# Masked attention in a decoder layer: row scores of two units taken together, and all remainders of the probabilities made on GpSimd

### Which function is being tuned?

```python
scores = jnp.einsum('bhqd,bhkd->bhqk', qh, kh) * scale
scores = jnp.where(mask == 0, jnp.float32(-1000000000.0), scores)
probs = jax.nn.softmax(scores, axis=-1)
atten = jnp.einsum('bhqk,bhkd->bhqd', probs, vh)
return atten.transpose(0, 2, 1, 3).reshape(b, n, c)
...
x = _layernorm(x + _L0_xattn_ref(x, ctx_1024, ctx_1024, mask_Bx1xSxS2_ik1), axis=-1)
```

### What does the change do?

In the masked attention the row scores of units t+19 and t+20 are made together in every odd step t, and unit 19's ahead of the first step. GpSimd makes the remainders of all units, in pairs; VectorE makes none. VectorE's `gather` (the sum of the two parts of a finished head's output) comes after the maxima of its step and no longer before them. The values product of a head's first unit is made in the step of its second. The self-attention keeps its order.

```diff
-        def on_vector(u):
-
-            return not causal and u % UH == 4
-
...
         def lows_of(u):
 
             j, b = spot(u)
-            if on_vector(u) or not causal and u % PAIR == 0 and not on_vector(u + 1):
-                return None
-            if not causal and u % PAIR == 1 and not on_vector(u - 1):
-                return j, 0, b + width(u)
+            if not causal:
+                return (j, 0, b + width(u)) if u % PAIR == 1 else None
             return j, b, b + width(u)
...
+        def values_at(t):
+
+            k = t % UH
+            if causal or k > 1:
+                return (t,)
+            return (t - 1, t) if k == 1 else ()
+
+        def rows_at(t):
+
+            if causal:
+                return (t + SLEAD,)
+            return (t + SLEAD, t + SLEAD + 1) if t % 2 else ()
...
-                    if on_vector(u):
-                        pe.wait_ge(lo_v, i * LV + lows_by(u, True))
-                    else:
-                        pe.wait_ge(lo_g, i * LG + lows_by(u, False))
+                    pe.wait_ge(lo_g, i * LG + lows_by(u))
...
+                    if not causal:
+                        ahead(0, SLEAD, False)
 
                 def step(i, t, last):
-                    ahead(i, t + SLEAD, last)
+                    for u in rows_at(t):
+                        ahead(i, u, last)
                     late_max(i, t + ELEAD, last)
                     if within(last, t + ELEAD):
                         key_scores(i, t + ELEAD)
-                    values(i, t)
+                    for u in values_at(t):
+                        values(i, u)
...
-                def low(i, u):
-                    n, at, kt = keys_of(u)
-                    if not on_vector(u):
-                        return
-                    dve.wait_ge(expd, i * CS + chunks_by(u) + 2)
-                    j, b = spot(u)
-                    q = slice(b, b + width(u))
-                    nc.vector.tensor_tensor(plo[j][:, q], p32[j][:, q], high_of(u), ALU.subtract).then_inc(lo_v, 1)
-
...
                 def step(i, t, last):
                     n = to_finish(i, t, 0)
-                    if n is not None:
+                    if n is not None and causal:
                         gather(i, n)
                     ahead(i, t + SLEAD, last)
-                    if within(last, t + ELEAD - 3):
-                        low(i, t + ELEAD - 3)
+                    if n is not None and not causal:
+                        gather(i, n)
```

More of the change, by code:

```diff
@@ L652, in attention_phase @@
         expd = sem("expd")
-        lo_v, lo_g = sem("lo_v"), sem("lo_g")
+        lo_g = sem("lo_g")
         pv_done = sem("pv_done")
@@ L793, in lows_of, with lows_by @@
             j, b = spot(u)
-            if on_vector(u) or not causal and u % PAIR == 0 and not on_vector(u + 1):
-                return None
-            if not causal and u % PAIR == 1 and not on_vector(u - 1):
-                return j, 0, b + width(u)
+            if not causal:
+                return (j, 0, b + width(u)) if u % PAIR == 1 else None
             return j, b, b + width(u)
-        def lows_by(u, vector):
-            if vector:
-                return sum(on_vector(m) for m in range(u + 1))
+        def lows_by(u):
             return sum(lows_of(m) is not None for m in range(u + 1)) + (lows_of(u) is None)
-        LV, LG = lows_by(HB * UH - 1, True), sum(lows_of(m) is not None for m in range(HB * UH))
+        LG = sum(lows_of(m) is not None for m in range(HB * UH))
+        def values_at(t):
[7 more added lines that the diff above has]
+            return (t + SLEAD, t + SLEAD + 1) if t % 2 else ()
         def within(last, u):
```

### What does the profiler show before the change?

How to read it: one execution, slowest core, us unless ns; L and a number is a source line. 1 busy time by engine, 2 the same in 40 slices (tenths; PEclk the granted TensorE clock), 3 DMA queues, 4 the chain that set the end, 5 groups by cost and what they waited for, 6 DMA issues and landing times. The chain is left out here.

```text
span 3026.1 us, 77400 instructions
## 1 busy us (share of the span) xinstructions
PE 2630.5 (87%) x24211; PEld 1421.5 (47%) x24211; DVE 2272.2 (75%) x4433; ACT 1873.4 (62%) x3765; POOL 1815.4 (60%) x1206
## 2 busy tenths in 40 slices
PE   7999788888887969999999999993999999704999
PEld 4555345555554534555555555551444444301444
DVE  8888767777776777888888888875434467798776
ACT  3444377777776536777777777774333577696333
POOL 3444489999998318999999999995000244300000
PEclk9999999999999989999999999996999999856999
DMA  8999734444444761122233233225534688897432
GB/s 304 335 330 329 237 97 132 129 137 126 131 135 129 253 230 45 52 83 89 79 111 95 79 111 95 79 61 173 184 151 166 214 266 288 284 405 283 134 109 83
DMA packets 327409, 511.13 MB, mean 169 GB/s; under 512 B 40108, under 2 KB 160940, under 8 KB 327288
## 3 DMA queue, kind: packets, MB, share of 16 engines
q1 hardware_dynamic: 323816, 502.94, 49.8%
q0 software_dynamic: 1952, 6.29, 0.6%
q10 hardware_dynamic: 1520, 0.43, 0.1%
HBM read 262.27 MB, written 194.28 MB: 151 GB/s over the span
## 5 line engine op out<-in xcount | busy, mean ns | idle before, releaser
L1360 POOL TENSOR_TENSOR cross_plo<-cross_p 128x2048 f16<-128x2048 f32 (+1 forms) x256 | 859.7, 3388 | 45.2 <-ACT cross_p L1134 45.2
L1248 DVE CUSTOM_DVE_ANT_0 cross_junk<-cross_sc,rows 128x1024 bf16<-128x1024 f32 x512 | 618.0, 1222 | 108.2 <-PE cross_sc L990 98.9
L1134 ACT ACTIVATE cross_p<-cross_st 128x512 f32<-128x512 f32 x1024 | 556.2, 595 | 209.5 <-PE cross_st L1037 209.5
L1360 POOL TENSOR_TENSOR self_plo<-self_p 128x1024 f16<-128x1024 f32 (+7 forms) x512 | 578.1, 1164 | 12.2 <-ACT self_p L1134 11.9
L1134 ACT ACTIVATE self_p<-self_st,self_strip 128x512 f32<-128x512 f32 (+3 forms) x768 | 415.1, 582 | 137.3 <-PE self_st L1035 108.2
L1248 DVE CUSTOM_DVE_ANT_0 self_junk<-self_sc,self_strip 128x1024 bf16<-128x1024 f32 (+7 forms) x512 | 371.2, 753 | 130.0 <-PE self_sc L996 129.4
L1032 PE MATMUL cross_st<-cross_qa,cross_ka 97*128 97x512 f16 x1024 | 395.7, 386 | 2.4 <-ACT cross_p L1134 1.0
L1037 PE MATMUL cross_st<-rows,idbig 128*128 128x512 f16 x1024 | 391.1, 382 | 0.0
L1061 PEld LDWEIGHTS cross_o<-cross_vh,cross_p 128*128 128x128 bf16 x4096 | 270.0, 97 | 77.3 <-issue 22.4
L1061 PE MATMUL cross_o<-cross_vh,cross_p 128*128 128x65 f16 x4096 | 297.4, 191 | 6.0 <-POOL cross_plo L1360 5.6
L1982 POOL TENSOR_SCALAR v_w<-v_w 128x512 f32<-128x512 f32 x96 | 60.1, 626 | 396.1 <-ACT v_w L1959 396.0
(11 more groups left out here) (277 smaller groups left out, 5889.7 us busy)
## 6 DMA issues: line engine op xcount, KB each, us to landing
self_strip<-self_strips SPq DMA_DIRECT2D x60, 516.0 KB, 3.1
scr_gate<-gt_y SPq DMA_DIRECT2D x96, 256.0 KB, 2.1
v_w<-scr_gate SPq DMA_DIRECT2D x96, 256.0 KB, 4.1
scr_h<-v_w SPq DMA_DIRECT2D x96, 256.0 KB, 4.1
scr_up<-v_y SPq DMA_DIRECT2D x48, 256.0 KB, 4.3
wu_hi<-scr_h SPq DMA_DIRECT2D x24, 512.0 KB, 9.5
wu_lo<-scr_h SPq DMA_DIRECT2D x24, 512.0 KB, 10.5
j_u<-scr_up SPq DMA_DIRECT2D x24, 512.0 KB
```

What stands on the lines that cost most here:

```text
L1134: nc.scalar.activation(p32[j][:, b + q0 - a:b + q1 - a], stp[cc % 2][:, 0:q1 - q0], ACT.Exp, bias=bias, scale=SM).then_inc(expd, 1)
L1248: nc.vector.tensor_tensor_reduce(junk[slot % 2][:, 0:w], sc[slot % 2][:, 0:w], bias, 1.0, -3e38, ALU.add, ALU.max, qmax[n % 2][:, qt:qt + ...
L1360: nc.gpsimd.tensor_tensor(plo[j][:, a:z], p32[j][:, a:z], high, ALU.subtract).then_inc(lo_g, 1)
```

### What were the times without the change?

| | |
|---|---|
| median of 3 runs | 3028.96 us (3028.1 to 3029.84) |
| profiled execution | 3026.1 us span |
| masked attention, row scores | first start 1121.8, last 2021.1 us |
| GpSimd's masked remainders | first start 1144.1, last 2046.2 us |
| units in 1500 to 1900 us | 226 |
| 1150 to 1250 us (no row additions): PE, DVE, ACT, POOL busy | 99.91, 80.29, 75.36, 93.77 us |
| 1450 to 1650 us (with row additions): PE, DVE, ACT, POOL busy | 199.35, 173.64, 153.56, 198.39 us |

### Did it help?

Change in run time: +1.2%.

The changed kernel takes 3068.27 us (median of 4 runs, 3064.48 to 3070.33); the kernel before took 3029.4 us beside it (4 runs). The ratio is 1.0125, with a 95% interval of 1.0113 to 1.0137: 38.9 us slower. The profiled execution has a span of 3062.7 us.

The account below looks back on a forecast made before the run. GpSimd was to bound the masked attention: 921 us of remainders plus 28 of row additions, 949 us against 906 before. With some 4 us of idling the stage grows by about 47 us, to 3075 us, range 3056 to 3088.

Parts of the forecast that it names:

- The main cause: Masked attention: GpSimd, making all remainders, needs 14.4 us a head, 15.0 with rows; the stage grows by about 47 us.
- The price of a remainder: GpSimd in the masked attention: an undisturbed remainder of 2048 columns takes 3.60 us, so 256 x 3.597 = 921 us.
- only get lighter: VectorE in the masked attention gets lighter without its remainder; no cost was given for it.
- only shift slack: Masked attention: the later head sums and values products merely shift slack; no time was given for them.
- the over-sized term: GpSimd's stage in the masked attention: 949 us of work against 906 before, some 4 us idling, growth about 47 us.
- TensorE at 13.4 us a head: Masked attention: two of four product-height changes go per pair of units, saving 0.8 us a head on TensorE.
- The rival of a faster GpSimd: Masked attention: remainders drop to about 3.3 us, 13.8 us a head with rows; kernel near 2998 us; chance of faster 0.07.

### Why was the prediction right, and which of its steps missed?

**The main cause, as forecast: GpSimd.** Making all remainders on GpSimd gives it more work per head than TensorE has, and the stage takes GpSimd's time. With that move alone, and the old order on TensorE, the kernel took 3067.65 us; the whole change took 3068.27, and the kernel before 3027 to 3029. With half of the remainders left out, the new order took 3003.07. Before, GpSimd needed 13.6 us a head, or 14.2 us with half a row addition, against the 14.1 us that TensorE took in the old order with half of the remainders left out, and was idle for 2.8 us in 400. After, it makes four remainders of 2048 columns, about 14.25 us a head, or 14.9 us with half an addition, and is idle for 0.0 us in 400. The result, 3068.27 us, lies 7 us under the forecast of 3075 and inside its range of 3056 to 3088.

**The price of a remainder, right, its spacing slightly too large.** The forecast took 3.60 us, the duration of one that VectorE's own remainder did not disturb. All 256 took 3.60 to 3.63 us. But they start every 3.56 us, since neighbours overlap in the records: 912 us and not 921. Row additions and idling took 28 us of its stretch, where the forecast had 28 and 4. So GpSimd's stretch was 940 us and not 953, and grew by 34.6 us, not by 47. With the tail of the next paragraph the stage grew by 37.5 us.

**Missed: nothing was put down for VectorE's last row additions beside a full GpSimd.** The forecast had VectorE only get lighter. At the end of the stage a residual row addition on VectorE took 25.87 us, held up until GpSimd's last remainder ended; in the kernel before it took 2.38. The sums of a head stood behind it in program order, and the last head's values products ran after GpSimd was done: a tail of 7.2 us where it had been 1.9. With the last two row additions made on GpSimd the tail was 1.5 us. The step that the later head sums and values products "only shift slack" stands as far as the runs show: with the remainders moved alone, in the old order, an addition was held up for 22.32 us, GpSimd then stood idle for 5.4 us before its last remainder, and the kernel was as slow. Without the 5.3 us of longer tail the stage would have grown by some 32 us and not 47, so the forecast came within 7 us partly by luck: this cost, left out, made up for part of the over-sized term. The Trainium skill, "SBUF — State Buffer", section "Who interferes with whom", says that a VectorE instruction with two SBUF inputs contends with a GpSimd instruction that reads SBUF, and that the loser is blocked. The trace agrees for this addition, which has two float32 inputs in SBUF.

**Over-sized: TensorE at 13.4 us a head.** The forecast took two of four changes between 32-row and full products out of each pair, at 0.1 us each, 0.8 us a head. The changes cost what was said: the row scores took 0.32 us for one unit and 0.54 us for two, and values products followed by other full products took 0.45 us instead of 0.53. The forecast read the price from a weight load that the trace marks as waiting for ScalarE, but the 0.31 us from the last row scores to the key scores stayed where ScalarE was done 0.17 us or more before. Yet with half of GpSimd's remainders left out, TensorE needed 13.90 us a head in the new order and 14.10 us in the old; the kernels took 3003.07 and 3019.91 us. Of 0.8 us, 0.35 went to the turning of the maxima, where TensorE now waits for ScalarE, 0.14 to key scores, and 0.12 net to one head in four that takes 14.4 us. This did not touch the forecast, because GpSimd was slower still: the term was never on the path. The Trainium skill, "TensorEngine Tiling (Array Packing)", section "Key Properties", states that changing the tiling mode drains TensorE. The 0.1 us beside each change in these traces fits that.

**The rival of a faster GpSimd fell.** It needed remainders of about 3.3 us once VectorE made none; in the runs where VectorE made none, the shortest of 2048 columns took 3.59 us.

**Why one part alone does not help either.** With VectorE's remainder put back and the new order kept, the kernel took 3037.02 us, 0.33% over the one before. VectorE's remainder then stands between the maxima of two units whose row scores were made together, and one paired stretch of row scores per head grew from 0.54 to 1.18 us, since TensorE waits there for VectorE to empty a buffer. So the new order suffers from VectorE's remainder, and GpSimd has no room for what VectorE gives up.

### What carries over to other kernels?

When two engines are both full, cost the receiver of moved work per repetition before anything else: 64 remainders moved to an engine with 2.8 us of idle time in 400 cost more than the lighter TensorE order could return. Then size a saving on the other full engine by what its neighbours allow, not by its own timeline: removing 0.8 us a head from TensorE returned 0.2, because TensorE then waited for buffers that ScalarE and VectorE empty. And an engine that becomes full can hold up another's rare instruction for many of its own; look for such instructions in the last round, where little work is left to hide the delay.

### What did the runs show of the hardware?

- A VectorE `tensor_tensor` with two inputs in SBUF did not get in between GpSimd's back-to-back remainders of 2048 columns: it took 25.87 us in the changed kernel and 22.32 us with the remainders moved alone. It took 2.38 us in the kernel before, 1.73 us with GpSimd's work halved, and 0.65 us with GpSimd done. In the changed kernel it waited for the rest of one GpSimd instruction and for seven more.
- A full GpSimd alone does not explain this. In the kernel before, the remainders also followed each other without a recorded gap in most places, and VectorE's two-input instructions got in every time at the first boundary that they met. Each of these lay between a remainder of 1024 columns and one of 2048; the boundaries that were passed over lay between two of 2048. What decides it, the runs do not show.
- VectorE's maxima (1.22 us, one input in PSUM), its head sums (0.49 us for two, one input in PSUM) and its row statistics (0.69 us) kept their times to within 0.01 us beside the same gapless GpSimd.
- A remainder of 1024 columns takes 1.22 us on VectorE at best and 1.89 us on GpSimd. In the kernel before, VectorE's took 1.67 us in the median and 3.91 us at most, and a GpSimd one that met it 4.58 us instead of 3.60: the contention cost both.
- Row scores of two units back to back, each two products on different 32 rows of the array, started 0.22 to 0.23 us apart. From the last of them to the first full product it was 0.31 us. From the last values product to row scores it was 0.11 us, and to another full product 0.03.
